# Causal attentions' front on one Trainium2 core: values' projection in pieces, first maxima earlier, last projection later

## The chip, the cores and the metric

One core of a Trainium2 chip runs the whole program in one launch. The metric is the device time of one execution in microseconds; three executions of the kernel before gave 1561.82, 1567.68 and 1570.22 us, median 1567.68 us. The engines are TensorE (PE for matmuls, PEld for loading its weights), VectorE (DVE), ScalarE (ACT), GpSimd (POOL) and SyncE (SP, which issues most DMAs).

## What is computed

Eight sublayers act in turn on a residual `x` of 2 x 512 tokens and 512 columns, each as `x = x + f(layernorm(x))`: attention A, a linear layer with routed low-rank experts, a state space model, the expert layer again, attention M, a 4-bit linear layer, attention across the heads of one token, and the 4-bit layer again. The change touches the two causal attentions, A and M. Cut to what matters:

```
q = (x @ wq).reshape(b, s, 32, 16)
k = (x @ wk) ; v = (x @ wv)         # A: 8 key/value heads of 16; M: one
scores = einsum(q, k) / 4, causal mask
out = softmax(scores) @ v ; return out @ wo
```

## The kernel before

Both attentions run the same code. All engines walk one list of steps, `STEPS`, made by `attention_steps`; each engine does its own share of a step and the shares are tied by semaphores, in list order on every engine.

- **proj i** (10 of them, `PROJ`): 0 is the keys of batch 0, 1 to 4 the queries of batch 0 in four blocks of 128 columns, 5 the keys of batch 1, 6 to 9 the queries of batch 1. PE (L319) multiplies over KC = 4 parts of the contraction; the profile shows each f32 matmul of this form as two instructions, so one projection is eight. ACT (L450) casts the result to bf16 as the high part, DVE (L488) subtracts it, POOL (L555, L557) makes the middle and the low part, SP writes the three to HBM (L277) and reads them back as rows of Q6 or K6 (L284, L291). Behind some projections POOL also fills the rows of ones of K6 (L569): in A behind projections 2 to 9, in M behind 2 and 6.
- **v n**: the values of batch n, 16 short matmuls (L329, 32 instructions), one block of 128 tokens after another; outputs are 128 columns wide in A and 16 in M. ACT copies them (L460).
- **fill g f**: scores of group g (8 heads of one batch, 8 groups), 22 fills a group. A fill writes one PSUM bank with the scores of one query tile for one, two or four heads (L351) and adds the mask (L353); DVE takes the negative row maximum (L497).
- **nmt g**: POOL has split the group's maxima in three bf16 parts (L578 to L581, at the step named in `SPLIT_AT`); PE transposes them (L362), DVE copies (L506), POOL sends three DMAs (L594) that put them as rows 96 to 98 of Q6.
- **st u**: 128 units of transposed scores of two heads (L382), ACT takes the exponential (L469), POOL clears the triangle (L587); **pv v** multiplies with the values (L395). Unit 16 g first waits for the DMAs of nmt g. Fills of later groups lie between the units; tq, tb and out (L406, L414, L423) turn and project the output.

Projections, fills, nmt, tq, tb and out share a ring of NA = 3 PSUM banks, in the order of `RING`: the step of index a first waits until DVE has finished step a - 3,

```
pe.wait_ge(m["ring"], a - NA + 1)
```

The order ahead of the units is written out by hand: projections 0 to 5; six fills of group 0; projection 6; eight fills; projection 7; eight fills; v 0; fills 0 to 4 of group 1 with nmt 0 behind; projection 8; v 1; projection 9; then unit 0, eleven fills, unit 1, a fill, unit 2, a fill, unit 3, pv 0, two fills, unit 4, a fill, unit 5, pv 1. SP handles the projections in their order and, behind projection 9, issues the loads that belong to later stages (`later`: in A the output weights and all weights of the expert layer, in M the output weights).

Of the kernel before, what the change touches and what calls it, by code (L numbers as in the profile page):

```python
# [11 lines left out]
P = 128  # L12
BATCH, SEQ, DIM = 2, 512, 512
TOK = BATCH * SEQ
NT = TOK // P
# [14 lines left out]
def hybrid_kernel(nc, x, a_wq, a_wk, a_wv, a_wo, m_win, m_convw, m_convb, m_wx, m_wdt, m_bdt, m_alog, m_d, m_group,  # L30
# [3 lines left out]
    with ctx:  # L34
# [3 lines left out]
        def sem(name):  # L38
            return ctx.enter_context(nc.semaphore(name))
# [125 lines left out]
        att_names = ["wo", "fill", "ring", "hi", "mid", "lo", "v_ps", "v_sb", "nm3", "st", "exp", "tri", "pv", "o_sb", "ones", "wk", "wv"]  # L165
        SPL = 3
        am = {s: {n: sem(f"{n}{s}") for n in att_names} for s in KV}
        for s in KV:
            am[s].update(spl_out=[sem(f"spl_out{s}{i}") for i in range(SPL)],
                         wq=[sem(f"wq{s}{mm}") for mm in range(KC if s == ATTN_A else 1)], back_k=[sem(f"back_k{s}{b}") for b in range(BATCH)],  # L170
# [38 lines left out]
        def attention_steps():  # L209
# [8 lines left out]
            steps = [("proj", i) for i in range(6)]  # L218
            steps += ahead[:6] + [("proj", 6)] + ahead[6:14] + [("proj", 7)] + ahead[14:NF] + [("v", 0)]
            done = NF + NMT_BEHIND + 1  # L220
            steps += ahead[NF:done] + [("proj", 8), ("v", 1), ("proj", 9)]
            for u in range(UNITS):
                want = min(len(ahead), NF + NMT_BEHIND + 1 + -(-(u + LEAD) * (NF + 1) // PER))
                steps.append(("st", u))
                if u % 2 and u >= 3:
# [17 lines left out]
        SPLIT_AT = {("fill", g + 1, 1): g for g in range(GROUPS - 1)}  # L243
# [55 lines left out]

        def attention_pe(pe, s, nxt):  # L300
            m, kv = am[s], KV[s]
            group = HEADS // kv
            for step in STEPS:
                if step[0] == "proj":
                    i = step[1]
                    kind, mm, b = PROJ[i]
                    a = ring_of(step)
                    if kind == "k":
                        pe.wait_ge(m["wk"], DMA)
                    elif s == ATTN_A:  # L310
                        pe.wait_ge(m["wq"][mm], DMA)
                    else:
                        pe.wait_ge(m["wq"][0], KC * DMA)
                    pe.wait_ge(xt_ready, NT * s + (NTB if b == 0 and (i < 2 or s == ATTN_A) else NT))
                    w = a_wk_sb[:, :, 0:kv * HD] if kind == "k" else a_wq_sb[:, :, mm * P:mm * P + P]
                    if a >= NA:
                        pe.wait_ge(m["ring"], a - NA + 1)
                    for k in range(KC):
                        last = nc.tensor.matmul(PS[0:w.shape[2], ABANKS[a % NA], :], w[:, k, :], XT[:, k, b * SEQ:b * SEQ + SEQ],  # L319
                                                start=k == 0, stop=k == KC - 1)  # L320
                    last.then_inc(m["fill"], 1)
                    transposes(pe, s, BEHIND[s].get(i, ()))
                elif step[0] == "v":
                    n = step[1]
                    pe.wait_ge(m["wv"], DMA)
                    pe.wait_ge(xt_ready, NT * s + NTB * (n + 1))
# [1238 lines left out]
```

## Time and profile before

| what | value |
|---|---|
| three executions | 1561.82, 1567.68, 1570.22 us |
| profiled execution, its own time | 1570.47 us |
| its span, mean granted TensorE clock | 1568.7 us, 0.894 |
| PE busy | 1305.1 us (83%) |
| DVE busy | 1004.4 us (64%) |
| POOL busy | 765.8 us (49%) |
| ACT busy | 520.7 us (33%) |
| attention A, 0 to 258 us | PE 238.22, DVE 144.59, ACT 105.46 us busy |
| attention M, 1024 to 1267 us | PE 231.75, DVE 137.32, ACT 100.78 us busy |

The span is the time from the first to the last instruction. The times of instructions are from the span's start. A matmul's end is modelled and overlaps the next one's start, so the distance between two starts says more of TensorE than the durations. The granted clock is a share of 2.4 GHz; 0.50 is 1.2 GHz.

### The profile page before, as it was taken

What the parts mean: (1) busy time and instruction counts of PE and PEld (TensorE: products, weight loads), DVE (VectorE), ACT (ScalarE), POOL (GpSimd) and SP (SyncE); (2) the same over time, 40 slices, a digit from 0 to 9 for tenths busy, and PEclk for the clock granted to TensorE, in tenths of its full rate; (3) what the DMA queues carried; (4) which work ended last, traced back from release to release, by engine and by line L of the source; (5) the groups of instructions that cost most, each with busy time, mean ns of one, the idle gap of its engine ahead of it and who ended that gap; (6) DMA issues with size and microseconds to landing.
All of it is one profiled execution on the core that took longest, in us unless ns stands there. A gap on an engine that the chain in (4) does not pass through costs nothing.

```text
span 1568.7 us, 20799 instructions
## 1 busy us (share of the span) xinstructions
PE 1305.1 (83%) x8212; PEld 625.9 (40%) x8212; DVE 1004.4 (64%) x1289; ACT 520.7 (33%) x918; POOL 765.8 (49%) x826
## 2 busy tenths in 40 slices
PE   7899999995587879974877889789999988967558
PEld 3545535431232324421333335335455344435454
DVE  3477743577999996569999975444777344004843
ACT  2056543115444441045444421011664511111111
POOL 5344334202999995019999973142443353001203
PEclk9999999996798989967898999898999999977558
DMA  6560001115000000141000012045200020855001
GB/s 191 160 148 3 2 2 28 59 47 222 8 7 14 7 14 14 34 169 68 7 14 7 1 31 55 0 110 121 51 3 3 2 81 26 125 101 73 4 3 54
DMA packets 75232, 81.10 MB, mean 52 GB/s; under 512 B 12192, under 2 KB 62752, under 8 KB 72960
## 3 DMA queue, kind: packets, MB, share of 16 engines
q1 hardware_dynamic: 73600, 79.38, 20.0%
q8 instruction: 65, 1.06, 0.3%
q0 software_dynamic: 1536, 0.40, 0.1%
q14 instruction: 31, 0.25, 0.1%
HBM read 62.79 MB, written 16.58 MB: 51 GB/s over the span
## 4 chain that ended last, share of the span: by engine, by line
PE 49%; POOL 26%; DVE 13%; issue 6%; DMA 3%; ACT 3%; SPq 0%; DVEq 0%; ACTq 0%; POOLq 0%
POOL arena L1066 11%; POOL Wg L1066 5%; PE PS L319 5%; PE PS L395 5%; PE PS L351 4%; POOL arena L1038 4%; PE PS L382 4%; PE PS L919 4%; PE PS L898 3%; PE PS L751 3%; PE PS L1263 3%; PE PS L629 3%; DMA heads_qkv<-arena 2%; POOL Wg L1038 2%; PE PS L423 2%
## 5 line engine op out<-in xcount | busy, mean ns | idle before, releaser
L497 DVE TENSOR_REDUCE nmf<-PS 128x1 f32<-128x384 f32 (+3 forms) x352 | 203.6, 635 | 42.2 <-PE PS L353 42.1
L469 ACT ACTIVATE arena<-PS 128x1024 f32<-128x1024 f32 (+3 forms) x256 | 172.3, 707 | 146.2 <-PE PS L382 145.8
L949 PE MATMUL PS<-arena,ident 128*128 128x512 f32 x336 | 175.0, 658 | 49.0 <-POOL arena L1038 49.0
L1066 POOL TENSOR_TENSOR arena<-arena 128x1024 f32<-128x1024 f32 x84 | 195.7, 2351 | 2.2 <-DVE arena L1141 1.4
L587 POOL TENSOR_SCALAR_AFFINE_SELECT arena<-arena 128x256 f32<-128x256 f32 x256 | 103.0, 408 | 174.3 <-ACT arena L469 155.6
L1019 ACT ACTIVATE PS<-arena 128x511 f32<-128x511 f32 x256 | 165.7, 679 | 49.9 <-DVE arena L1152 30.0
L949 PE MATMUL PS<-Wg,ident 128*128 128x512 f32 x176 | 100.9, 716 | 75.0 <-DVE Wg L1156 39.9
L351 PE MATMUL PS<-arena 96*128 96x384 bf16 (+3 forms) x512 | 130.8, 305 | 9.9 <-DVE arena L488 5.2
L1152 DVE TENSOR_TENSOR_SCAN PS<-PS,arena 128x1024 f32<-128x1024 f32 x54 | 123.3, 2284 | 10.1 <-POOL arena L1066 9.2
L949 PEld LDWEIGHTS PS<-arena,ident 128*128 128x128 f32 x336 | 68.7, 211 | 148.0 <-issue 78.9
L898 PE MATMUL PS<-XT,arena 128*128 128x512 f32 x256 | 125.7, 607 | 0.0
L114 POOL TENSOR_SCALAR rstd<-mv 128x1 f32<-128x1 f32 x64 | 22.9, 359 | 187.3 <-DVE mv L108 187.3
L382 PE MATMUL PS<-arena 99*128 99x256 bf16 (+3 forms) x512 | 109.4, 300 | 3.0 <-ACT arena L469 2.8
L1066 POOL TENSOR_TENSOR Wg<-arena 128x1024 f32<-128x1024 f32 x44 | 104.6, 2394 | 0.3
L395 PE MATMUL PS<-arena 128*32 128x512 f32 (+3 forms) x1024 | 95.5, 444 | 7.3 <-POOL arena L587 5.8
L353 PE MATMUL PS<-mask_qk,identb 128*128 128x128 bf16 x512 | 99.2, 222 | 0.0
L1050 POOL TENSOR_TENSOR arena<-arena 128x512 f32<-128x512 f32 x16 | 23.1, 1445 | 154.9 <-DVE arena L1132 154.9
L143 ACT COPY XT<-PS 128x512 f32<-128x512 f32 x64 | 36.9, 588 | 176.3 <-PE PS L137 176.2
L1263 PE MATMUL PS<-XT,arena 128*128 128x512 f32 x192 | 93.2, 646 | 0.3 <-ACT arena L1321 0.3
L1246 POOL TENSOR_TENSOR arena<-arena 128x512 f32<-128x512 f32 x16 | 17.0, 1060 | 156.3 <-DVE arena L1358 156.3
L949 PEld LDWEIGHTS PS<-Wg,ident 128*128 128x128 f32 x176 | 38.5, 228 | 135.7 <-POOL Wg L1038 49.6
L1350 DVE TENSOR_REDUCE arena<-PS 128x16 f32<-128x512 f32 x16 | 10.8, 678 | 118.5 <-PE PS L1277 118.5
(175 smaller groups left out, 2317.9 us busy)
## 6 DMA issues: line engine op xcount, KB each, us to landing
arena<-bc_dram SPq DMA_DIRECT2D x16, 1024.0 KB, 12.1
arena<-in_m_win SPq DMA_DIRECT2D x32, 256.0 KB, 2.7
split_q<-arena SPq DMA_DIRECT2D x48, 128.0 KB
arena<-split_q SPq DMA_DIRECT2D x16, 384.0 KB, 4.8
heads_qkv<-arena SPq DMA_DIRECT2D x24, 256.0 KB, 2.3
arena<-heads_qkv SPq DMA_DIRECT2D x12, 512.0 KB, 9.8
arena<-split_q SPq DMA_DIRECT2D x16, 256.0 KB, 5.6
X<-in_x SPq DMA_DIRECT2D x4, 512.0 KB, 5.7
```

Of the source, the lines that this page charges most:

```text
L351: nc.tensor.matmul(o, Q6[0:96, hh, q0:q0 + P], K6[0:96, hh // group, b * SEQ:b * SEQ + w], start=True, stop=False)
L382: last = nc.tensor.matmul(o, K6[0:99, hh // group, k0:k0 + P], Q6[0:99, hh, k0:(b + 1) * SEQ], start=True, stop=True)
L395: last = nc.tensor.matmul(PS[32 * j:32 * j + 32, OB, kt * P:SEQ], V[:, b * NTB + kt, hh // group, :], PT[:, v % 2, j, 0:w], start=kt == 0, ...
L469: nc.scalar.activation(PT[:, v % 2, 2 * pair:2 * pair + 2, 0:w], PS[:, 2 + u % 2 * 2:4 + u % 2 * 2, 0:w], ACT.Exp, scale=SCALE).then_inc(m ...
L497: nc.vector.tensor_reduce(nmf[:, g % 2, qt, h:h + n], PS[:, ABANKS[a % NA], 0:n * (qt + 1) * P].rearrange("p (h n) -> p h n", h=n), AX.X, ...
L587: nc.gpsimd.affine_select(out=tri, in_=tri, compare_op=ALU.is_ge, fill=0.0, base=0, pattern=[[0, 2], [1, P]], channel_multiplier=-1).then_ ...
L898: last = nc.tensor.matmul(PS[:, 6 + R % 2, :], win[:, n % 3, k, :], XT[:, k, b * SEQ:b * SEQ + SEQ], start=k == 0, stop=k == KC - 1)
L949: last = nc.tensor.matmul(PS[:, 4 + k % 2, :], ident[:, :], chunk_buffer(q)[:, e, :], start=False, stop=c == NCH - 1 and e == 1)
L1019: last = nc.scalar.activation(PS[:, q % 2 * 2 + e, 1:SEQ], dt_[:, i, 1:SEQ], ACT.Exp, scale=Aneg[:, i, 2 * c + e:2 * c + e + 1])
L1066: nc.gpsimd.tensor_tensor(chunk_buffer(q), dtu[:, k % 2, :].unsqueeze(1).broadcast_to([P, 2, SEQ]), Bbc[:, 2 * c:2 * c + 2, :], ALU.mult). ...
L1152: nc.vector.tensor_tensor_scan(v if on_pool(q) else dA, dA, v, 0.0, ALU.mult, ALU.add).then_inc(m["scn"], 1)
L1263: last = nc.tensor.matmul(PS[:, u % 4, :], hw[i][:, k, mm * P:mm * P + P], XT[:, k, b * SEQ:b * SEQ + SEQ], start=k == 0, stop=k == KC - 1)
```

## The change

The values' projections become pieces of one token block (`vt`), one behind each three fills of group 0. Projection 6 joins the first six. nmt 0 stands behind fill 1 of group 1 instead of fill 4, and POOL splits the first group's maxima at fill 0 of group 1. Projections 7 and 8 follow, 8 in parts over the contraction (`pk`) with fills 2 and 3 of group 1 between them, then fill 4 and unit 0. Projection 9 stands behind unit 1. The ring, the matmuls and their operands are the same. The weights' semaphores become one list: in A each load has its own as before, in M every step waits for all six loads.

The order ahead of pv 1 is now: projections 0 to 6; then eight times three fills and a piece (the last two piece slots have three fills and one fill ahead of them); fills 0 and 1 of group 1; nmt 0; projection 7; part 0 of projection 8, fill 2, part 1, fill 3, parts 2 and 3; fill 4; unit 0; eleven fills; unit 1; projection 9; a fill; unit 2; a fill; unit 3; pv 0; two fills; unit 4; a fill; unit 5; pv 1.

```diff
@@ -162,12 +162,12 @@
 
         KV = {ATTN_A: 8, ATTN_M: 1}
         DMA = 16
-        att_names = ["wo", "fill", "ring", "hi", "mid", "lo", "v_ps", "v_sb", "nm3", "st", "exp", "tri", "pv", "o_sb", "ones", "wk", "wv"]
+        att_names = ["wo", "fill", "ring", "hi", "mid", "lo", "v_ps", "v_sb", "nm3", "st", "exp", "tri", "pv", "o_sb", "ones"]
         SPL = 3
         am = {s: {n: sem(f"{n}{s}") for n in att_names} for s in KV}
         for s in KV:
             am[s].update(spl_out=[sem(f"spl_out{s}{i}") for i in range(SPL)],
-                         wq=[sem(f"wq{s}{mm}") for mm in range(KC if s == ATTN_A else 1)], back_k=[sem(f"back_k{s}{b}") for b in range(BATCH)],
+                         w=[sem(f"w{s}{i}") for i in range(6 if s == ATTN_A else 1)], back_k=[sem(f"back_k{s}{b}") for b in range(BATCH)],
                          back_q=[sem(f"back_q{s}{mm}") for mm in range(KC)] + [sem(f"back_q{s}late")],
                          mt_in=[sem(f"mt_in{s}{i}") for i in range(2)])
         split_q = {s: nc.dram_tensor(f"split_q{s}", [HEADS, 3, HD, TOK], BF16, kind="Internal").ap() for s in KV}
@@ -215,13 +215,28 @@
                 if n >= NF and n % NF == NMT_BEHIND - 1:
                     ahead.append(("nmt", n // NF - 1))
             ahead += [None] * NMT_BEHIND + [("nmt", GROUPS - 1)]
-            steps = [("proj", i) for i in range(6)]
-            steps += ahead[:6] + [("proj", 6)] + ahead[6:14] + [("proj", 7)] + ahead[14:NF] + [("v", 0)]
+            def projected(*which):
+                return [x for i in which for x in [("pk", i, k) for k in range(KC - 1)] + [("proj", i)]]
+
             done = NF + NMT_BEHIND + 1
-            steps += ahead[NF:done] + [("proj", 8), ("v", 1), ("proj", 9)]
+            steps = projected(*range(7))
+            pieces = [("vt", n, t) for n in range(BATCH) for t in range(NTB)]
+            for n, piece in enumerate(pieces):
+                steps += ahead[3 * n:min(3 * n + 3, NF)] + [piece]
+                if piece[2] == NTB - 1:
+                    steps.append(("v", piece[1]))
+            early = ahead[NF:done - 1]
+            steps += early[:2] + [ahead[done - 1]] + projected(7)
+            for n, piece in enumerate(projected(8)):
+                steps.append(piece)
+                if n < 2:
+                    steps.append(early[2 + n])
+            steps += early[4:]
             for u in range(UNITS):
                 want = min(len(ahead), NF + NMT_BEHIND + 1 + -(-(u + LEAD) * (NF + 1) // PER))
                 steps.append(("st", u))
+                if u == 1:
+                    steps += projected(9)
                 if u % 2 and u >= 3:
                     v = (u - 3) // 2
                     steps.append(("pv", v))
@@ -240,7 +255,7 @@
             return steps
 
         STEPS = attention_steps()
-        SPLIT_AT = {("fill", g + 1, 1): g for g in range(GROUPS - 1)}
+        SPLIT_AT = {("fill", g + 1, 1 if g else 0): g for g in range(GROUPS - 1)}
         SPLIT_AT["fill", GROUPS - 1, NF - 1] = GROUPS - 1
         RING = [x for x in STEPS if x[0] in ("proj", "fill", "nmt", "tq", "tb", "out")]
 
@@ -297,39 +312,43 @@
             copies_back(NPJ - 1)
             later()
 
+        WK, WQ, WV = 0, 1, 5
+
+        def weights_in(pe, s, i):
+
+            if s == ATTN_A:
+                pe.wait_ge(am[s]["w"][i], DMA)
+            else:
+                pe.wait_ge(am[s]["w"][0], 6 * DMA)
+
         def attention_pe(pe, s, nxt):
             m, kv = am[s], KV[s]
             group = HEADS // kv
             for step in STEPS:
-                if step[0] == "proj":
-                    i = step[1]
+                if step[0] in ("pk", "proj"):
+                    i, k = step[1], step[2] if step[0] == "pk" else KC - 1
                     kind, mm, b = PROJ[i]
-                    a = ring_of(step)
-                    if kind == "k":
-                        pe.wait_ge(m["wk"], DMA)
-                    elif s == ATTN_A:
-                        pe.wait_ge(m["wq"][mm], DMA)
-                    else:
-                        pe.wait_ge(m["wq"][0], KC * DMA)
+                    a = ring_of(("proj", i))
+                    weights_in(pe, s, WK if kind == "k" else WQ + mm)
                     pe.wait_ge(xt_ready, NT * s + (NTB if b == 0 and (i < 2 or s == ATTN_A) else NT))
                     w = a_wk_sb[:, :, 0:kv * HD] if kind == "k" else a_wq_sb[:, :, mm * P:mm * P + P]
                     if a >= NA:
                         pe.wait_ge(m["ring"], a - NA + 1)
+                    last = nc.tensor.matmul(PS[0:w.shape[2], ABANKS[a % NA], :], w[:, k, :], XT[:, k, b * SEQ:b * SEQ + SEQ],
+                                            start=k == 0, stop=k == KC - 1)
+                    if step[0] == "proj":
+                        last.then_inc(m["fill"], 1)
+                        transposes(pe, s, BEHIND[s].get(i, ()))
+                elif step[0] == "vt":
+                    n, t = step[1:]
+                    weights_in(pe, s, WV)
+                    pe.wait_ge(xt_ready, NT * s + NTB * (n + 1))
                     for k in range(KC):
-                        last = nc.tensor.matmul(PS[0:w.shape[2], ABANKS[a % NA], :], w[:, k, :], XT[:, k, b * SEQ:b * SEQ + SEQ],
+                        last = nc.tensor.matmul(PS[:, OB if n == 0 else 5, t * kv * HD:(t + 1) * kv * HD],
+                                                XT[:, k, (n * NTB + t) * P:(n * NTB + t + 1) * P], a_wv_sb[:, k, 0:kv * HD],
                                                 start=k == 0, stop=k == KC - 1)
-                    last.then_inc(m["fill"], 1)
-                    transposes(pe, s, BEHIND[s].get(i, ()))
-                elif step[0] == "v":
-                    n = step[1]
-                    pe.wait_ge(m["wv"], DMA)
-                    pe.wait_ge(xt_ready, NT * s + NTB * (n + 1))
-                    for t in range(NTB):
-                        for k in range(KC):
-                            last = nc.tensor.matmul(PS[:, OB if n == 0 else 5, t * kv * HD:(t + 1) * kv * HD],
-                                                    XT[:, k, (n * NTB + t) * P:(n * NTB + t + 1) * P], a_wv_sb[:, k, 0:kv * HD],
-                                                    start=k == 0, stop=k == KC - 1)
-                    last.then_inc(m["v_ps"], 1)
+                    if t == NTB - 1:
+                        last.then_inc(m["v_ps"], 1)
                 elif step[0] == "fill":
                     g, f = step[1:]
                     b, h0 = g * GH // HEADS, g * GH % HEADS
@@ -1398,13 +1417,13 @@
 
         def attention_weights(sp, s, wq, wk, wv):
             kw = wk.shape[1]
-            sp.dma_start(a_wk_sb[:, :, 0:kw], wk.rearrange("(k p) n -> p k n", p=P)).then_inc(am[s]["wk"], DMA)
+            sp.dma_start(a_wk_sb[:, :, 0:kw], wk.rearrange("(k p) n -> p k n", p=P)).then_inc(am[s]["w"][WK], DMA)
             for mm in range(KC):
                 sp.dma_start(a_wq_sb[:, :, mm * P:mm * P + P], wq[:, mm * P:mm * P + P].rearrange("(k p) n -> p k n", p=P)
-                             ).then_inc(am[s]["wq"][mm if s == ATTN_A else 0], DMA)
+                             ).then_inc(am[s]["w"][WQ + mm if s == ATTN_A else 0], DMA)
                 if s == ATTN_A and mm == 1:
                     load_x(sp, range(NT // 4, NT // 2))
-            sp.dma_start(a_wv_sb[:, :, 0:kw], wv.rearrange("(k p) n -> p k n", p=P)).then_inc(am[s]["wv"], DMA)
+            sp.dma_start(a_wv_sb[:, :, 0:kw], wv.rearrange("(k p) n -> p k n", p=P)).then_inc(am[s]["w"][WV if s == ATTN_A else 0], DMA)
 
         def load_x(sp, pairs):
             x_tiles = x.rearrange("b (t p) c -> p (b t) c", p=P)
```

## Rows read from the trace of the kernel before

**Rows 1.** Busy time by stretch: from:to, length, busy us (count) per engine, PEclk, DMA share, GB/s
```profile
38.60:79.20 40.60, 36.21 (x185) 20.58 (x185) 17.98 (x32) 3.89 (x12) 14.46 (x20) 0.92 0.61 164
...
88.00:110.00 22.00, 21.70 (x199) 10.45 (x192) 15.83 (x28) 13.19 (x21) 10.36 (x27) 1.00 0.71 188
```
**Rows 2.** Timeline of PE in attention A: start, length, line, form, count [idle before]
```profile
35.47 3.17 PE L319 MATMUL PS<-XT,arena 128*128 128x512 f32 x7
...
60.74 4.96 PE L329 MATMUL PS<-arena,XT 128*128 128x128 f32 x32
65.54 0.22 PE L351 MATMUL PS<-arena 96*128 96x128 bf16 x1
...
66.35 0.27 PE L351 MATMUL PS<-arena 96*128 96x256 bf16 x1
...
68.15 0.39 PE L362 MATMUL PS<-identb,nm 128*24 128x128 bf16 x4 [0.20 <-DVE nmf L497]
...
72.21 3.73 PE L329 MATMUL PS<-arena,XT 128*128 128x128 f32 x32
75.78 3.60 PE L319 MATMUL PS<-XT,arena 128*128 128x512 f32 x8
79.22 0.60 PE L382 MATMUL PS<-arena 99*128 99x512 bf16 x2
...
85.53 0.59 PE L382 MATMUL PS<-arena 99*128 99x512 bf16 x2
...
90.09 0.85 PE L395 MATMUL PS<-arena 128*32 128x384 f32 x8
```
**Rows 3.** Timeline of DVE in attention A
```profile
49.02 4.73 DVE L497 TENSOR_REDUCE nmf<-PS 128x1 f32<-128x384 f32 x8
...
57.63 4.33 DVE L497 TENSOR_REDUCE nmf<-PS 128x1 f32<-128x384 f32 x8
...
80.03 0.69 DVE L488 TENSOR_TENSOR arena<-PS,arena 128x512 f32<-128x512 f32 x1 [6.31 <-ACT arena L450]
80.64 7.06 DVE L497 TENSOR_REDUCE nmf<-PS 128x1 f32<-128x384 f32 x13
```
**Rows 4.** Timeline of ACT in attention A
```profile
79.42 0.59 ACT L450 CAST arena<-PS 128x512 bf16<-128x512 f32 x1 [2.66 <-PE PS L319]
```
**Rows 5.** Timeline of POOL in attention A
```profile
62.99 0.24 POOL L581 TENSOR_TENSOR nm<-nmr,nm 128x32 bf16<-128x32 f32 x1
...
82.75 0.95 POOL L569 MEMSET arena<- 3x1024 bf16 x1
83.77 0.42 POOL L587 TENSOR_SCALAR_AFFINE_SELECT arena<-arena 128x256 f32<-128x256 f32 x1
...
96.42 1.56 POOL L594 DMA_DIRECT2D arena<-arena  x3
```
**Rows 6.** Timeline of PE in attention M
```profile
1044.46 3.61 PE L319 MATMUL PS<-XT,arena 128*16 128x512 f32 x8
...
1068.32 5.31 PE L329 MATMUL PS<-arena,XT 128*128 128x16 f32 x32
...
1084.40 5.05 PE L319 MATMUL PS<-XT,arena 128*128 128x512 f32 x8
...
1100.16 0.85 PE L395 MATMUL PS<-arena 128*32 128x384 f32 x8
```
**Rows 7.** Short stretches at a lower granted clock, columns as in rows 1
```profile
42.00:44.00 2.00, 1.84 (x5) 0.71 (x4) 1.17 (x3) 0.00 (x0) 0.95 (x1) 0.68 1.01 306
...
1070.00:1072.00 2.00, 2.00 (x13) 2.00 (x12) 0.00 (x0) 0.00 (x0) 0.74 (x4) 0.53 1.13 194
```
**Rows 8.** L594's DMAs, 60 to 110 us, then 1060 to 1110 us
```profile
DMA to landing us min/median/max: 1.7/3.7/5.5
...
DMA to landing us min/median/max: 1.7/1.9/2.6
```
**Rows 9.** Timeline of PE in attention A: unit 16
```profile
103.04 0.60 PE L382 MATMUL PS<-arena 99*128 99x512 bf16 x2 [0.17 <-DMA arena<-arena]
```

## The prediction

> **What bounds the kernel now.** I read first the busy time by stretch. From 88 us on, in the loop of units, PE is busy 21.70 of 22.00 us at full clock while DVE has 15.83: TensorE bounds it [rows 1]. So what is gained ahead of pv 1 (at 90.09 us in A, 1100.16 us in M [rows 2, 6]) is carried to the end of the attention, and the stages behind it just start earlier. Ahead of the units, 38.6 to 79.2 us, PE shows 36.21 of 40.60 us, but at a clock of 0.92 [rows 1], and the timelines say what hides in it. There the work alternates: DVE's maxima hold the fills (eight in 4.73 us, eight in 4.33 us [rows 3]), PE's own part being smaller, and then whole projections hold PE while DVE has nothing (idle 6.31 us ahead of 80.03 us [rows 3]). In such stretches the granted clock also falls to 1.2 GHz: 0.68 over 42 to 44 us, behind the first fills, and 0.53 over 1070 to 1072 us, behind the third eight [rows 7]. v 0 takes 4.96 us across such a fall against 3.73 us for v 1 [rows 2], 5.31 us in M [rows 6].
>
> **Prices.** A projection: 3.44 us, from 75.78 to 79.22 us. A values' unit at full clock: 3.57 us, from 72.21 to 75.78 us, so a piece 0.89 us [rows 2]. A projection's ring bank comes free when DVE's subtraction ends, 80.03 + 0.69 = 80.72 us, 1.50 us behind the end of the matmuls at 79.22 us [rows 2, 3]. A maximum: (4.73 + 4.33)/16 = 0.57 us [rows 3]. PE's own price of fills: the first two of a group take 66.35 - 65.54 = 0.81 us [rows 2] for 1,792 columns (scores and mask); a group has 14,336, so 6.5 us. The split maxima are there at 62.99 + 0.24 = 63.23 us, 1.27 us behind the last maximum (57.63 + 4.33 = 61.96 us) [rows 3, 5].
>
> **The change, step by step, in A, at full clock.** Let F be the end of projection 6.
> - Projection 6 joins the others. Projection 5's last seven matmuls start at 35.47 us; seven at 0.43 us end at 38.5 us [rows 2]. F = 38.5 + 3.44 = 42.0 us. What ACT's cast waits for (projection 3's writes) comes before that, I take nothing for it.
> - The two first fills go at once, the third waits for projection 6's bank to F + 1.5, as it waited for projection 5's before: no new wait. Then PE has 6.5 - 0.8 = 5.7 us of fills and eight pieces, 7.1 us, to F + 14.3, and DVE 22 x 0.57 = 12.5 us, to F + 14.0. They are nearly equal, and three banks between them smooth it; I add 0.4 us for waits: the last maximum at F + 14.7. Costs from both sides: no wait at all, or nothing hidden (12.5 + 7.1 us instead of 12.8), 6.8 us more. I take the low side, as PE went from fill to fill in a row wherever DVE was ahead.
> - The split now stands in the open: maxima at F + 14.7, split at F + 16.0. PE meanwhile does the last piece and fills 0 and 1 of group 1 and waits some 0.3 us. nmt 0, 0.4 us: projection 7 starts at F + 16.3.
> - Projection 7, 3.44 us. **A new stall:** part 0 of projection 8 is index 35 of the ring, projection 7 index 32, and fills 2 and 3 (33, 34), which have free banks, are queued on PE behind that part. PE stands still for the 1.5 us of cast and subtraction. Then 3.44 us and the two fills, 0.6 us: projection 8 ends at F + 16.3 + 9.0 = F + 25.3.
> - The maxima's DMAs are issued by POOL right behind nmt 0 and landed within 5.5 us at worst [rows 8]; unit 0 comes 9 us later: hidden. Projection 7's POOL work is queued behind their issue and is not late by it.
> - Fills 5 to 15 up to unit 1: before, unit 1 started 85.53 - 80.72 = 4.81 us behind the subtraction [rows 2, 3]. Now fill 4's maximum, 0.5 us, is on top, and the same handshake of 1.5 us: unit 1 at F + 25.3 + 6.8 = F + 32.1. This wait is DVE's and isn't filled by anything. Unit 1 and projection 9: + 0.45 + 3.44 = F + 36.0. ACT's second exponential hides under projection 9.
> - **A second new stall.** POOL does projection 9's two parts and its ones (0.95 us [rows 5]) ahead of the triangles of units 2 and 3, and pv 1 waits for these. Before, the cast started at 79.42 us, 0.2 us behind the matmuls, and the first triangle at 83.77 us [rows 4, 5]: 4.55 us behind the matmuls, two triangles 0.8 us more. So pv 1 at F + 36.0 + 5.4 = F + 41.4; without it PE would be there 1.8 us sooner. In M no ones follow projection 9: F + 40.4.
> - A: 42.0 + 41.4 = 83.4 us against 90.09 us: 6.7 us. M: projection 5 ends at 1044.46 + 3.44 = 1047.9, F = 1051.3, pv 1 at 1091.7 us against 1100.16 us: 8.4 us, less 0.3 us for its slower short pieces: 8.1 us. Together 14.8 us; of these 4.7 us are time that the lower clock cost in the rows shown (4.96 - 3.57 for v 0 in A, 5.31 - 3.57 for v 0 and 5.05 - 3.44 for projection 9 in M [rows 2, 6]), and what it cost projection 6 in A [rows 7] is in it too.
> - Waits on the weights: in M all six loads are issued in the stage before, and the first projection waited for the keys' load alone; should the others be late, it would show ahead of projection 0; nothing. More waits on PE: the fills wait each and follow one another without a gap; nothing.
>
> **What I take off.** (a) The clock. In A projection 9, behind v 1, went at full clock [rows 2]; the first fall came behind six fills that DVE held [rows 7], and fills 5 to 15 now stand like this in front of projection 9: 4 in 10, 1.7 us, so 0.6 us. In M, with its pieces of 16 columns, projection 9 behind v 1 took 5.05 us and v 0 behind fills 5.31 us [rows 6]. Now they lie among fills for 14 us. If the whole stretch went at 1.2 GHz, fills would cost up to twice 6.5 us and pieces 5.31/4 = 1.33 us, 23.6 us instead of 14: 9 us lost. At none, nothing. I take 3 us. (b) The maxima of group 1: before, POOL issued their DMAs at 96.42 us and unit 16 started at 103.04 us, just released by them (0.17 us) [rows 5, 9]. They meet the weights that SP loads behind projection 9. That projection ends at 78.0 us now and 79.2 us before, so the loads start about as before, but the maxima come 6 us earlier, into their middle. Landing was 5.5 us at most with the loads beside it and 1.9 us in the median in M [rows 8]. I take 0.7 us for both attentions; it could be 0 to 6 us in A.
>
> The sum: 14.8 - 0.6 - 3.0 - 0.7 = 10.5 us. On the profiled execution's own 1570.5 us (span 1568.7 us and 1.8 us around it) that is 1560.0 us. This execution lies 2.8 us above the median of the three, so I forecast 1557.2 us.
>
> On (a), the Trainium skill (TensorE: Matmul & The Clock Gate, section "A second HAM failure mode: psum-queue depth-cycling") tells of a kernel whose PE idles briefly between groups of matmuls as it cycles through PSUM banks, and whose clock goes up and down for it. That speaks against pieces among ring fills; by it both attentions' fronts would flicker, which is the first rival's time. The trace so far agrees only in part: 0.68 and 0.53 behind runs of fills, 1.00 in others [rows 1, 7].
>
> On (b), the Trainium skill (DMA: Bandwidth & Descriptors, section "Queues, rings and completion order") says that each DMA engine takes turns between the queues that have work. By it POOL's small DMAs pass the bulk in a few us wherever they meet it, and nothing would be lost; the trace's 5.5 us agree.
>
> **Rivals.**
> 1. The clock flickers in both fronts. A low clock costs the 14 us of fills and pieces 9 us each if it is all low; half of it low in both is 9 us, instead of my 3.6 us for clock. 14.8 - 9 - 0.7 is a gain of 5 us, 1562.7 us. For it: both falls stand behind fills. Against: in A projection 9 behind v 1 kept its 3.44 us. 0.15.
> 2. Group 1's maxima land only with the weights. A gains nothing (6 us less) : gain 4.5 us, 1563.2 us. For it: unit 16 was waiting already. Against: the landing of 5.5 us inside the same traffic. 0.10.
> 3. The pieces don't hide: DVE waits behind each. 6.8 us in each attention, and no fall of the clock: gain 14.8 - 13.6 - 0.7 = 0.5 us, 1567.2 us. For it: PE and DVE are matched within 0.3 us. Against: three banks. 0.07.
> 4. Slower: the clock stays at 1.2 GHz from the first fill to unit 0 in both. 9 us for the fills and pieces and 6.9 us for projections 7 and 8, 16 us each, 32 us less 14.8: 17 us slower, 1585 us. It decides once nearly half of that stretch is low. Against: in A, v 1 and projection 9 were back at full clock after v 0's fall [rows 2]. 0.05.
>
> **How the numbers follow.** The forecast has 0.63, with a gain of 7 to 15 us (1553 to 1561 us). About 0.5%, 7.8 us, is what a measurement can tell from no change. Faster by more: nearly all of the forecast and a little of rivals 1 and 2, 0.66. Within: the rest of 1 to 3 and the forecast's edge, 0.28. Slower: 0.06. The range, with all of the sum on one side and rivals 1 and 2 on the other, is 1550 to 1566 us.
>
> **What would show it.** Projection 6 right behind 5, F near 42 us. Unit 0 near F + 25.5, 67.5 us, against 79.22 us. A PE gap of 1.5 us between projections 7 and 8, and one of 1 to 2 us ahead of pv 1, released by L587. pv 1 near 83.4 us in A; near 1085 us in M on a timeline that is itself some 6 us early, and 3 us later if the clock falls. Unit 16 released by L594's DMA. The forecast is wrong if the 22 fills of group 0 take over 17 us, if the granted clock is under 0.8 over them, or if unit 16 comes over 14 us behind pv 1 (12.95 us before).

## The result and the profile after

The changed kernel takes 1558.95 us in the median of 20 executions (1554.74 to 1568.44), the one before 1565.87 us in the median of 20 (1561.82 to 1570.22). The ratio is 0.9966, with a 95% interval of 0.9951 to 0.9982: 5.3 us less by the ratio, 6.9 us by the medians. The interval excludes 1, so the kernel is faster, but the gain is half to two thirds of the 10.5 us forecast; it is less than the 7.8 us that the prediction had called the least a measurement can tell from nothing. The profiled execution has 1558.06 us around a span of 1556.3 us, 12.4 us under that of before. Only some 10 us of this arise in the two attentions (table below); the rest lies in stages that the change does not touch.

The page of the changed kernel, busy time by engine: PE has as many matmuls (8212) as before, and 1297.2 instead of 1305.1 us busy with them.

```profile
PE 1297.2 (83%) x8212; PEld 624.2 (40%) x8212; DVE 1005.0 (65%) x1289; ACT 521.4 (33%) x918; POOL 766.8 (49%) x826
```

Busy time by stretch, changed kernel (columns as in rows 1). The rows are fills and pieces of A, the same of M, a stretch of M behind unit 16, and A behind pv 1:

```profile
42.00:54.00 12.00, 12.00 (x107) 10.24 (x108) 11.40 (x21) 0.77 (x4) 2.71 (x3) 1.00 0.78 228
1050.00:1062.00 12.00, 11.74 (x107) 9.76 (x108) 11.48 (x22) 0.40 (x4) 2.28 (x3) 1.00 0.89 194
1102.00:1106.00 4.00, 2.48 (x19) 1.11 (x20) 1.70 (x4) 1.83 (x3) 0.41 (x1) 0.86 0.22 49
...
84.00:88.00 4.00, 4.00 (x33) 2.44 (x31) 2.54 (x4) 0.77 (x2) 1.63 (x6) 0.57 1.14 173
```

In the first two rows PE is busy 12.00 and 11.74 of 12 us and DVE 11.4: the pieces fill the gaps of rows 1's first stretch (DVE 17.98 of 40.60 us) and both engines work at once, at full clock. The last two are losses where rows 1 has a busy PE at full clock from 88 us on: PE idle for 1.5 of 4 us at a clock of 0.86, and busy at a clock of 0.57.

The chain of waits in A, changed kernel (start, length, what):

```profile
55.80 0.70 DVE nmf L516
56.52 0.38 PE PS L381 x4
56.90 3.65 PE PS L337 x8
60.57 0.59 ACT arena L469
61.18 0.70 DVE arena L507
61.89 0.14 issue
62.02 1.10 PE PS L337 x2
...
74.19 3.45 PE PS L337 x8
77.66 0.60 ACT arena L469
78.28 0.70 DVE arena L507
79.03 0.61 POOL arena L574
79.73 1.16 POOL arena L576
80.94 0.96 POOL arena L588
81.97 0.78 POOL arena L606 x2
82.79 0.85 PE PS L414 x8
...
90.70 0.99 POOL arena L613 x2
91.69 6.07 DMA arena<-arena
97.81 0.60 PE PS L401 x2
```

Read from above: nmt 0 and projection 7 (56.52 to 60.55 us), then PE waits until 62.02 us for the bank of projection 7, as ACT's cast and DVE's subtraction have to come first. Projection 9 (74.19 us) is followed by cast, subtraction, POOL's two parts and its ones, two triangles, and only then pv 1 at 82.79 us. And unit 16 at 97.81 us hangs on the DMAs of group 1's maxima, 6.07 us in flight. In [rows 5, 9] the distance from POOL's issue to unit 16 was 6.6 us and the DMAs arrived as PE came; here it is 7.2 us (90.65 to 97.81) and PE stands.

The same in M:

```profile
1089.16 0.85 PE PS L414 x8
...
1095.55 0.99 POOL arena L613 x2
1096.54 6.94 DMA arena<-arena
1103.52 0.60 PE PS L401 x2
```

Starts on PE's timeline, in us from the first projection of the attention, which takes out what differs ahead of it:

| kernel | A: nmt 0 | unit 0 | unit 1 | unit 16 | unit 32 | M: nmt 0 | unit 0 | unit 1 | unit 16 | unit 32 |
|---|---|---|---|---|---|---|---|---|---|---|
| before | 54.83 | 65.90 | 72.21 | 89.72 | 108.99 | 51.43 | 64.19 | 70.50 | 87.68 | 106.94 |
| changed | 43.45 | 53.36 | 60.09 | 84.74 | 104.01 | 42.27 | 52.18 | 58.74 | 81.26 | 101.81 |

The gain shrinks on the way: 12.1 us in A and 11.8 us in M at unit 1, 5.0 and 5.1 us at unit 32. (A's first 16 matmuls took 1.3 us less in this execution than in that of before, 8.56 against 9.83 us. Nothing in the change does that: it is luck, and it is in A's 5.0 us.) Projection 9, which now comes behind unit 1, is 3.4 us of the shrinkage in each attention and belongs to it. Of the rest, 2.1 us in A and 1.7 us in M go between pv 1 and unit 16 (12.95 us in A and 12.63 us in M before, 15.02 and 14.36 us now), and 1.3 us in M behind unit 16. The question is what takes them, and why the median shows still less.

### The profile page after: what moved, and what is told of

The parts are those of the page before. It is cut to its first block, busy times and chain, and to the rows that moved or that the text cites. A ratio compares the mean times of both kernels' runs of the same rounds, so it can differ in the third digit from the quotient of the medians.

```text
span 1556.3 us, 20873 instructions
## 1 busy us (share of the span) xinstructions
PE 1297.2 (83%) x8212; PEld 624.2 (40%) x8212; DVE 1005.0 (65%) x1289; ACT 521.4 (33%) x918; POOL 766.8 (49%) x826
## 3 DMA queue, kind: packets, MB, share of 16 engines
q8 instruction: 65, 1.06, 0.3%
## 4 chain that ended last, share of the span: by engine, by line
PE 49%; POOL 27%; DVE 12%; issue 6%; DMA 4%; ACT 2%; SPq 0%; DVEq 0%; ACTq 0%; POOLq 0%
POOL arena L1085 11%; POOL Wg L1085 5%; PE PS L337 5%; PE PS L414 5%; PE PS L370 4%; POOL arena L1057 4%; PE PS L401 4%; PE PS L938 4%; PE PS L917 3%; PE PS L770 3%; PE PS L648 3%; PE PS L1282 3%; DMA heads_qkv<-arena 2%; POOL Wg L1057 2%; PE PS L442 2%
## 5 line engine op out<-in xcount | busy, mean ns | idle before, releaser
L1265 POOL TENSOR_TENSOR arena<-arena 128x512 f32<-128x512 f32 x16 | 16.9, 1058 | 150.6 <-DVE arena L1377 150.6
```

## The experiments

Each kernel ran beside the kernel before, and the ratio is to that. The first four share one chip, the next four a second, the last four a third; the kernel before has medians of 1566.95, 1565.89 and 1565.97 us there. Ratios of different groups are compared below on that footing.

**1. Which of the three waits costs what.** Theory: the loads that delay group 1's maxima, the bank between projections 7 and 8, and POOL's share of projection 9 are separate losses. Rivals stand with each.

Loads held:
```diff
             copies_back(NPJ - 1)
+            sp.wait_ge(m["mt_in"][1], DMA * 3)
             later()
```


> The changed kernel, with SP's later loads (output weights, expert layer) held until group 1's maxima have landed. Theory (the loads delay these maxima: their DMA took 6 to 7 us in the changed kernel and unit 16 stood still for about 1 us in each attention): the landing of group 1's maxima drops to about 2 us, the wait ahead of unit 16 goes, and the time falls by 1 to 3 us against the changed kernel. Rival (the landing isn't the loads' doing, or unit 16 is late for another reason): landing stays over 4 us, no time moved; the loads themselves are needed only at 175 us, so they cost nothing by coming 10 us later.

Measured: 0.9959 (0.9940 to 0.9977), median 1561.62 us. Group 1's maxima land in 1.7, 1.9 and 2.1 us in A (least, median, most; L614 in this kernel), against 5.8, 6.0 and 6.1 us in the changed kernel, and no DMA wait is left ahead of unit 16 of A. In M they still take 4.5 to 4.7 us. For A the mechanism is as the theory says, but the time is within the changed kernel's interval. What this execution showed besides was more than the edit. In M, nmt 0 stands at 50.60 us instead of 42.27:

Busy time by stretch, loads held, M from the first fills to projection 7:
```profile
1048.00:1050.00 2.00, 2.00 (x20) 1.61 (x18) 2.00 (x5) 0.00 (x0) 1.86 (x3) 1.00 1.09 287
1050.00:1052.00 2.00, 2.00 (x14) 1.39 (x14) 1.77 (x4) 0.00 (x0) 0.05 (x1) 0.67 0.67 181
1052.00:1074.00 22.00, 22.00 (x105) 17.13 (x105) 10.29 (x18) 0.80 (x8) 2.56 (x7) 0.50 0.29 67
1074.00:1078.00 4.00, 2.51 (x6) 0.89 (x5) 0.69 (x1) 0.58 (x1) 0.24 (x1) 0.93 0.00 0
```
The clock falls to 1.2 GHz some 3 us into the fills and narrow pieces and stays there for 22 us, projection 7 included; unit 0 comes at 62.62 us, 10.4 us later than in the changed kernel's profile. The edit touches nothing in M ahead of this. So the order of the change in M has executions with and without this fall, and the changed kernel's profile happened to show one without. The times go with it: the six slower of these 12 executions (1563.36 to 1567.49 us) have a mean granted clock of 0.891 to 0.894 over the whole program, the six faster (1555.13 to 1559.87 us) 0.898 to 0.901.

Fills first:
```diff
-            steps += early[:2] + [ahead[done - 1]] + projected(7)
-            for n, piece in enumerate(projected(8)):
-                steps.append(piece)
-                if n < 2:
-                    steps.append(early[2 + n])
-            steps += early[4:]
+            steps += early[:2] + [ahead[done - 1]] + projected(7) + early[2:4] + projected(8) + early[4:]
```


> The changed kernel, with fills 2 and 3 of group 1 ahead of projection 8 instead of between its parts. Theory (PE stands still 1.5 us between projections 7 and 8, as projection 8 takes projection 7's bank and the two fills are queued behind its first part): the two fills, 0.6 us of PE, run inside that wait; unit 0 and pv 1 come 0.6 us earlier in each attention, 1.2 us together. Rival (parts with fills between them keep DVE fed under projection 8, which is worth as much): pv 1 moves by less than 0.3 us, as DVE's maxima up to fill 15 decide unit 1 either way.

Measured: 0.9981 (0.9965 to 0.9997). On the timeline unit 0 comes 9.24 us behind nmt 0 in both attentions instead of 9.91: the 0.67 us are there, as expected, and far too small for the time to tell.

POOL later:
```diff
-            for step in STEPS:
+            mine = [x for x in STEPS if x != ("proj", 9)]
+            mine.insert(mine.index(("st", 3)) + 1, ("proj", 9))
+            for step in mine:
```


> The changed kernel, with POOL's share of projection 9 (two parts, ones) behind the triangle of unit 3 instead of ahead of that of unit 2. Theory: the wait ahead of pv 1 (1.70 us, released by the triangle) goes, and with it the fall of the clock behind it in A (0.57 over 84 to 88 us), which cost another 1.5 us or so: in A group 1's maxima are sent 2 to 3.5 us earlier, in M 1 us. If unit 16 is held by the maxima's landing at the loads' pace, half of it is lost there. Time 2 to 4 us less than the changed kernel. Rival (the fall of the clock comes from the fills that DVE holds, not from the wait): the clock falls all the same, 1.7 us less in A and 0.8 us in M at pv 1.

Measured: 0.9984 (0.9968 to 1.0001), no gain on the changed kernel. pv 1 of A is 2.2 us earlier (67.56 us from the first projection against 69.72), but unit 32 is not (104.12 against 104.01 us). Busy time by stretch in A, this kernel, PE alone (length, busy, PEclk, DMA share, GB/s):

```profile
90.00:94.00 4.00, 4.00 (x45) 1.00 1.10 190
94.00:98.00 4.00, 1.52 (x12) 1.00 1.06 341
98.00:102.00 4.00, 4.00 (x25) 0.57 1.02 357
```
PE now reaches unit 16 well ahead of the maxima, stands for 2.5 of 4 us beside a DMA share of 1.06, and the clock falls behind that. The wait was moved, not removed. The theory had allowed for half of it to be lost at unit 16; by unit 32 all of it was. The rival's fall of the clock over the fills did not come in this execution (1.00 from 66 to 94 us).

All three edits:

> The changed kernel with all three edits: later loads held until group 1's maxima have landed, fills 2 and 3 ahead of projection 8, POOL's share of projection 9 behind the triangle of unit 3. Theory (three separate losses, of 1 to 1.5 us, 0.6 us and 1 to 3 us in each attention): the gains add up, 4 to 8 us less than the changed kernel, 11 to 14 us less than the kernel before. Rival (they are one loss, as a wait that goes at pv 1 comes back at unit 16 or in the maxima): little more than the best of the three alone.

Measured: 0.9955 (0.9938 to 0.9972), median 1559.65, lowest 1547.69 us of seven. In the profiled execution, the lowest, the sum is there (unit 32 of A at 101.03 us, of M at 99.00, 3.0 and 2.8 us ahead of the changed kernel); the others lie up to 16 us above it. Something else spreads the times.

**2. What spreads the times.** Theory: the fall of the clock over M's fills and narrow pieces.

The steps become lists of each attention; one takes the changed order, the other that of before:
```diff
+        def use(s):
+            new = s in NEW_IN        # (ATTN_A,) or (ATTN_M,)
+            STEPS[:] = NEW_STEPS if new else old_steps(NEW_STEPS)
```


> Attention A in the changed order, attention M in the order of before. Theory (M's pieces of 16 columns among fills sometimes bring the clock down for 20 us and more, which costs M some 8 to 10 us in those executions and makes the times spread over 14 us): without them the spread shrinks to that of the kernel before (some 9 us), and the time is 3 to 5 us below the kernel before, the gain of A up to unit 16 and no more. Rival (the spread comes from elsewhere, and each attention gives half of the gain): the spread stays, gain about 3 us.

Measured: 0.9975 (0.9962 to 0.9988), 1559.13 to 1567.27 us.

> Attention M in the changed order, attention A in the order of before. Theory: two groups of executions some 8 to 10 us apart, one 5 to 6 us faster than the kernel before and one 3 us slower; the median between 1 and 4 us faster. Rival (M gives its 5 us in every execution): a spread as before, median 5 us faster.

Measured: 1.0006 (0.9985 to 1.0027), 1557.77 to 1574.81 us. A alone gives 3.9 us in a spread of 8 us; M alone gives nothing and spreads over 17 us. Each new order is its attention's part of the changed kernel's list. In the profiled execution of M alone the clock fell at the end of the pieces (0.67 over 1062 to 1066 us, 0.50 over 1066 to 1070 us), and unit 0 stood at 54.75 us instead of 52.18. The times of M's order don't fall in two clean groups, as I had expected; they run from 8 us below the kernel before to 9 above, and the three slowest (1572.10 to 1574.81 us) have mean clocks of 0.890 and 0.891 against 0.902 in the fastest.

The direct test keeps the order and widens M's pieces:
```diff
-    PS[:, OB if n == 0 else 5, t * kv * HD:(t + 1) * kv * HD], ..., a_wv_sb[:, k, 0:kv * HD],
+    PS[:, OB if n == 0 else 5, t * P:(t + 1) * P], ..., a_wv_sb[:, k, :],
...
+            for c in range(P // kw):   # the values' weights loaded eight times side by side
```


> The changed kernel, with M's values computed eight times side by side, so that each matmul of a piece is 128 columns wide as in A (the weights are loaded eight times; only the first copy is used). Theory (it is the narrow pieces among fills that bring the clock down in M): a piece costs PE the same 0.85 to 0.95 us, the clock stays at 1.00 from the first fill to nmt 0 in M, the slow executions go, and the time is 2 to 5 us below the changed kernel, with a spread of 10 us or less. Rival (the fall has to do with the gaps or with the fills themselves): some executions still lie 8 us above the fastest, median as the changed kernel.

Measured: 0.9949 (0.9933 to 0.9964), 1556.30 to 1560.72 us: a spread of 4.4 us, where 8 of the changed kernel's 20 executions lie above 1560.72. Busy time by stretch in M, PE alone:

```profile
1046.00:1050.00 4.00, 3.40 (x30) 1.00 1.02 183
1050.00:1054.00 4.00, 4.00 (x39) 1.00 0.89 208
1054.00:1058.00 4.00, 4.00 (x40) 1.00 0.96 172
1058.00:1062.00 4.00, 4.00 (x40) 1.00 0.45 142
```
nmt 0 stands 42.54 us from the first projection against 42.27 with narrow pieces at full clock: eight times the columns cost PE 0.3 us, as with 128 or with 16 columns a piece takes 0.85 to 0.95 us. M's gain goes from 1.4 us (0.9975 to 0.9966) to 4.1 us (0.9975 to 0.9949), by the ratios, but the intervals of 0.9949 and 0.9966 overlap. What speaks for the width as the cause is the profiles and the spread. With narrow pieces in the changed order the clock fell over M's fills and pieces in two of six profiled executions, with wide ones in none of six; the times spread over 12 to 17 us with narrow pieces in M and over 4 to 11 us with wide ones, the kernel before over 8 to 10 us. The edit also adds seven small loads, for which every step of M waits; no run tells these from the width.

The wide pieces with the three edits of part 1:

> The wide pieces of M together with the three edits (later loads held until group 1's maxima have landed, fills 2 and 3 ahead of projection 8, POOL's share of projection 9 behind the triangle of unit 3). Theory: the clock's loss and the three waits are separate, so 6 to 10 us below the changed kernel, 12 to 16 us below the kernel before, 1550 to 1555 us. Rival (they are not separate, or the clock falls anyway): within 2 us of the three edits alone, 1558 to 1560 us.

Measured: 0.9904 (0.9886 to 0.9922), 1547.04 to 1554.03 us, median 1551.71: on top of the wide pieces the three edits bring 7 us more (0.9949 to 0.9904).

**3. Which parts of the change give the gain,** with M's pieces wide throughout.

Projection 9 ahead:
```diff
-            steps += early[4:]
+            steps += early[4:] + projected(9)
...
-                if u == 1:
-                    steps += projected(9)
```


> The wide pieces in M, and projection 9 again ahead of unit 0 instead of behind unit 1. Theory (moving projection 9 behind unit 1 is worth little: PE's 3.4 us stay, only some of DVE's backlog is hidden under it, and its POOL work makes pv 1 wait 1.7 and 0.8 us): pv 1 within 1 us of the wide pieces alone, the same time within 2 us. Rival (it is a part of the gain): 3 us or more slower than the wide pieces alone.

Measured: 0.9901 (0.9882 to 0.9920), median 1552.53 us. Putting projection 9 back ahead of unit 0 is 7.5 us *faster* (0.9949 to 0.9901). I had expected 2 us at most, and the rival a loss: both wrong.

Pieces only:
```diff
-            steps += early[:2] + [ahead[done - 1]] + projected(7)
-            for n, piece in enumerate(projected(8)):
-                steps.append(piece)
-                if n < 2:
-                    steps.append(early[2 + n])
-            steps += early[4:]
+            steps += early + [ahead[done - 1]] + projected(7, 8, 9)
...
-                if u == 1:
-                    steps += projected(9)
...
-        SPLIT_AT = {("fill", g + 1, 1 if g else 0): g for g in range(GROUPS - 1)}
+        SPLIT_AT = {("fill", g + 1, 1): g for g in range(GROUPS - 1)}
```


> Only the first part of the change: values in pieces between fills and projection 6 with the first ones (M's pieces wide); fills 0 to 4 of group 1, then nmt 0, then projections 7, 8 and 9 in a row ahead of unit 0. Theory (the hidden values are the gain; each unit was 3.6 us, two in each attention, and the rest of the reordering gives back in waits what it wins): time within 2 us of the wide pieces with the whole change, 1556 to 1561 us. Rival (each part gives its share): 3 us or more slower.

Measured: 0.9879 (0.9860 to 0.9898), median 1547.54 us, 19 us below the kernel before and the lowest of all, though its interval overlaps those of the kernels at 0.9901 to 0.9907. The chain of waits in A, this kernel:

```profile
58.78 10.55 PE PS L330 x24
69.35 0.59 ACT arena L462
69.97 0.69 DVE arena L500
70.66 4.53 DVE nmf L509 x8
75.23 0.34 PE PS L363
75.63 0.45 PE PS L394 x2
76.10 1.03 ACT arena L481
77.18 0.50 PE PS L394 x2
77.67 1.04 PE PS L407 x8
...
80.09 0.78 PE PS L407 x8
```
Three projections run in one piece of 10.55 us, as they take three different banks: the stall between 7 and 8 is gone, which in the changed kernel came from two ring steps put between them. From unit 1 (75.63 us) to pv 1 (80.09 us) nothing waits on POOL.

Compared with projection 9 ahead, nmt 0 is 1.6 us later here in A (45.11 against 43.52) and yet unit 0 0.9 us earlier (56.04 against 56.92). The order as a whole is better, but whether the early nmt 0 pays stays open: the stall of 1.5 us between projections 7 and 8 has gone too, and it is more than the 0.9 us.

The held loads alone, and POOL's later share alone, the edits of part 1, each with wide pieces:

> The wide pieces in M, and SP's later loads held until group 1's maxima have landed. Theory (in A the maxima of group 1 meet these loads): unit 16 of A no longer waits, 0.7 to 1 us gained in A, and 0 to 1 us in M, where the read-backs of projection 9 are on the queues as well: 1 to 2 us. Rival: nothing.

Measured: 0.9907 (0.9891 to 0.9922), 1550.83 to 1555.23 us: 6.6 us below the wide pieces alone (0.9949 to 0.9907), where 1 to 2 us were expected. That is nearly all that the three edits together bring.

> The wide pieces in M, and POOL's share of projection 9 behind the triangle of unit 3. Theory (the wait ahead of pv 1 goes, but PE then meets the wait for group 1's maxima, which land no earlier): pv 1 2 us earlier in A and 1 us in M, unit 16 about 1 us earlier or not at all, and a time within 1.5 us of the wide pieces alone. Rival (the waits are separate): 3 us faster.

Measured: 0.9962 (0.9940 to 0.9983), median 1559.24 us: no faster, and with a spread of 11.4 us (1555.32 to 1566.73) although M's pieces are wide. The four slower executions have a mean clock of 0.896 or 0.897, the four faster 0.898 to 0.903. Longest waits in A, 60 to 110 us, this kernel (who, for whom, total, times, longest):

```profile
PEld PS L401 <- DMA arena<-arena: 2.2, 1, 2.2
PE PS L401 <- DMA arena<-arena: 2.0, 1, 2.0
```

Unit 16 waits 2.0 us for its maxima instead of 0.7 in the changed kernel. Busy time by stretch, this kernel, PE alone (fills 5 to 15 of A, pv 1 to unit 16 and on in A, the same in M):

```profile
68.00:76.00 8.00, 7.59 (x37) 0.79 0.92 189
82.00:110.00 28.00, 25.35 (x230) 0.94 0.72 181
1090.00:1112.00 22.00, 19.59 (x150) 0.84 0.61 123
```

So wide pieces hold the clock over the fills and pieces, not elsewhere. The starts together, in us from the first projection:

| kernel | ratio | A: unit 1 | unit 16 | unit 32 | M: unit 1 | unit 16 | unit 32 |
|---|---|---|---|---|---|---|---|
| before | 1 | 72.21 | 89.72 | 108.99 | 70.50 | 87.68 | 106.94 |
| wide pieces | 0.9949 | 60.11 | 84.67 | 103.94 | 59.01 | 81.82 | 101.09 |
| and POOL later | 0.9962 | 60.08 | 83.39 | 103.99 | 59.02 | 81.69 | 103.63 |
| and loads held | 0.9907 | 60.89 | 82.81 | 102.07 | 59.02 | 79.81 | 99.08 |
| and all three edits | 0.9904 | 59.86 | 80.99 | 100.26 | 58.34 | 79.48 | 98.75 |
| and projection 9 ahead | 0.9901 | 63.23 | 80.82 | 100.09 | 62.28 | 79.47 | 98.73 |
| wide pieces only | 0.9879 | 62.36 | 80.51 | 99.78 | 61.04 | 78.35 | 97.62 |

The sums of what the two units 32 gain on before, 10.9, 8.3, 14.8, 16.9, 17.1 and 18.5 us, follow the gains by the ratios (8.0, 6.0, 14.6, 15.0, 15.5 and 18.9 us) in order, and in size within 3 us. They also part the kernels in two: in the profiles of the four that gain 14.6 us and more the clock stands at 1.00 through both fronts, while in the two others it falls in A at the fills ahead of unit 1 (0.79 over 68 to 76 us) and behind pv 1 or at unit 16 (0.94 over 82 to 110 us). Some of that is the edits and some the execution: the first of these falls lies ahead of anything that holding the loads touches.

The table shows the price of projection 9's place. Ahead of unit 0, unit 1 is 3 us later, but the stretch from unit 1 to unit 16 is 17.6 us in A instead of 24.6, and 17.2 instead of 22.8 in M. PE's own 3.4 us account for about half; the rest is the wait for POOL, the wait for the maxima and the clock behind them. How near the later loads come to the maxima does not explain it: SP issues A's loads 9.5 us ahead of POOL's issue in the kernel before (86.89 and 96.42 us), 5.4 us in the changed kernel (85.28 and 90.65), 5.6 us with projection 9 ahead (81.72 and 87.36) and 3.3 us with the wide pieces only (83.11 and 86.36), where the maxima take 6.1 to 6.4 us and the time is the lowest. What the two faster ones share with the kernel before is that POOL issues the maxima 6.3 us behind pv 1 of A; in the changed kernel and with wide pieces it is 7.9 us, across the fall of the clock, and with wide pieces and loads held, where the clock stayed up, 6.4 us.

## Why the prediction was right, and where it was off

**How right.** The time lies in the range, and 1.8 us from the forecast of 1557.2 us, but part of that is luck. The forecast stands on a median of three executions, 1567.68 us, and that of 20 is 1565.87 us. By the ratio the gain is 5.3 us, half of the forecast, and as near as can be to rival 1's 5 us and rival 2's 4.5 us. In the two profiled executions it is 10.1 us at the two units 32, nearly the 10.5 us of the sum, but only as errors cancel there: the clock, for which the sum has 3.6 us, took some 1.0 us in A and nothing in M ahead of pv 1, A's start gave 1.3 us of luck, and term (b) took 5.1 us instead of 0.7 (2.1 + 1.7 us up to unit 16, and 1.3 us behind it in M). And one of the signs that the prediction had named for being wrong did come: unit 16 stood over 14 us behind pv 1, 15.02 us in A and 14.36 us in M.

**What came as worked out.** Both engines work at once over the fills and pieces: from the first fill to nmt 0 16.1 us in A and 15.8 in M (forecast F + 15.9). The two stalls that the order itself makes came as worked out: 1.5 us between projections 7 and 8, and ahead of pv 1 1.70 us on the triangle. pv 1 came at F + 42.4 in A (69.72 - 27.31) and F + 40.5 in M (66.90 - 26.43), forecast F + 41.4 and F + 40.4; the 1.0 us in A are, at least in part, a fall of the clock over fills 11 to 15 (0.79 over 68 to 76 us), which I had weighed at 4 in 10. It shows in three of the twelve profiles with A's new order.

**Term (a), the clock in M: 3 us, and the mechanism as feared.** The changed kernel's profile showed none of it; one of the five others with M's new order and narrow pieces showed nearly the whole (nmt 0 8.3 us late, unit 0 10.4 us, as the fall went on over projection 7) and one a part (unit 0 2.6 us late). So the bound of 9 us was about right up to nmt 0 and short behind it. On the mean wide pieces give 2.7 us (1.4 us of gain instead of 4.1), near the 3 us, but with intervals that overlap. What the text had wrong was the shape: I took it as a size, and it comes in some executions and not in others, so one profile does not show it.

**Term (b), group 1's maxima: 0.7 us for both, and it cost the most.** This step failed. From pv 1 to unit 16 it took 12.95 us in A before [rows 2, 9] and 15.02 in the changed kernel. I counted only the landing itself, and took it from rows where PE was just on time [rows 8, 9]; the landing took up to 6.1 us in A and 7.1 us in M, not 5.5. The wait of 0.7 and 1.57 us for the DMA was not all: a wait of PE was followed by a lower clock (0.57 behind A's pv 1 and 0.86 behind M's unit 16 above; 0.57 in the kernel with POOL later). It need not be: of the six profiles in which A's pv 1 waits for POOL, the changed kernel, loads held and wide pieces have 0.72 over 83 to 89 us, and A only, fills first and wide pieces with loads held have 1.00. With wide pieces, holding the loads brought the stretch from pv 1 to unit 16 back from 14.91 to 12.64 us in A and from 14.66 to 12.63 us in M, which is what it was before. It was worth 3.9 us on the starts of unit 32 and 6.6 us by the ratios. So rival 2, whose price was 6 us, was nearer to the truth than 0.7, though not by its mechanism: the maxima did not land with the weights.

**The part-by-part working left out the alternative.** The sum took the 3.4 us of projection 9 as moved for nothing. It is in fact a part that loses: with it ahead of unit 0, 7.5 us less. The trace of before hinted at it: in the loop behind unit 1 PE is busy 21.70 of 22.00 us [rows 1], so nothing there waits to be filled.

The rivals: the first, flickering in both fronts, did not come as named (A's clock stays at 1.00 over fills and pieces in all profiles with its new order). The third and fourth did not come either: the pieces do hide, and no kernel was slower beyond its interval; M alone stood at 1.0006.

On the rule that a PE which idles between groups while it cycles through banks has its clock go up and down (the Trainium skill, TensorE: Matmul & The Clock Gate, "A second HAM failure mode: psum-queue depth-cycling"), the trace agrees in part: the fall over A's fills 11 to 15 (0.58 over 70 to 74 us) stands behind fills ahead of which PE had stood for 0.15 to 0.52 us. But over fills and pieces A, with the same banks and order, kept 1.00, and M with narrow pieces fell in two of six profiles, one of them with PE busy 22.00 of 22.00 us. So there the cycling alone was not it. On the Trainium skill's rule that DMA engines take turns between queues (DMA: Bandwidth & Descriptors, "Queues, rings and completion order"), the runs agree in part: group 1's maxima in A, issued from 90.65 us on, had landed at 97.8 us, while the 1 MB load of the expert layer, issued at 85.75 us, took 13.7 us. But the passing took 6 us, against 1.7 to 2.1 us with the loads held.

**What stays open:** why some executions of M's order fall and others don't; what spreads the times of the kernel with wide pieces and POOL later; and why holding the loads gives 6.6 us by the ratios where the starts of the one profile give 3.9.

## What to carry to other kernels

Put short matmuls into the gaps of an alternation between two engines; with M's pieces wide and the last three projections in a row behind them, that was worth 19 us here, more than the whole change. Where wider ones cost no more time, as here, make them wide. A step moved into a dense loop keeps its own price and takes its casts and other engines' work along; count what waits for these there, and try each part of a change alone. Repeat a profile before trusting it on the clock: the same code had it fall and not fall. Ring steps that need a copy between them should be spaced by their index in the ring, not by the eye.

## What the runs showed of the hardware that was not expected

A values' piece of eight matmuls costs PE nearly the same with 16 columns and with 128, 0.85 to 0.95 us. Over M's narrow ones the granted clock fell in two of six profiled executions, once to 1.2 GHz for 22 us with PE busy all of the time by the records (22.00 of 22.00 us); over the wide ones it fell in none of six. The width need not be the whole reason: in the kernel before, v 0 of A, with 128 columns, went through a fall as well (4.96 us against 3.73 for v 1).

DMAs of 8 KB each, from one place of SBUF to another, took 1.7 to 2.1 us to land with the loads held and 5.8 to 6.1 us beside them (A, loads held and changed kernel).
